# Four expert networks behind a graph attention: the products by pairs of experts, in two loops

**Profiler page.** The page is one execution under the profiler, slowest core; times in us unless marked ns, Lnnn a source line. Parts: engine busy times, 40 slices in busy tenths (PEclk is TensorE's granted clock), DMA queues, the critical chain, the costliest instruction groups (busy, mean ns, idle before and its releaser), DMA issues.

```text
span 1079.9 us, 15053 instructions
## 1 busy us (share of the span) xinstructions
PE 792.2 (73%) x4821; PEld 518.9 (48%) x4821; DVE 665.9 (62%) x1427; ACT 347.9 (32%) x528; POOL 173.5 (16%) x201
## 2 busy tenths in 40 slices
PE   4369910108989989989987887799489551787788
PEld 1212210107878878878842332544246331455567
DVE  3699778755656646646658677594674433330587
ACT  4321120004444535545532333510024221255340
POOL 5180010000000000000040000100003676720011
PEclk9589955558999999999999899999888876899699
DMA  8000000010000000000000000000010000100001
GB/s 307 0 1 1 1 0 0 2 79 2 2 1 0 0 0 0 0 0 0 0 1 1 0 0 0 2 1 1 2 42 16 7 7 7 7 3 0 3 1 79
DMA packets 11423, 15.51 MB, mean 14 GB/s; under 512 B 5569, under 2 KB 9153, under 8 KB 10993
## 3 DMA queue, kind: packets, MB, share of 16 engines
q1 hardware_dynamic: 8288, 13.87, 3.5%
q0 software_dynamic: 3088, 1.08, 1.4%
HBM read 10.35 MB, written 4.59 MB: 14 GB/s over the span
## 4 chain that ended last, share of the span: by engine, by line
PE 26%; DVE 14%; issue 9%; another core or an unknown queue 2%; ACT 2%; DVEq 1%; POOL 0%; DMA 0%; ACTq 0%; PEldq 0%; PEld 0%; POOLq 0%; SPq 0%
PE banks L1552 24%; DVE kept L1227 2%; DVE wide_buf L1187 1%; DVE wide_buf L1193 1%; PE banks L1833 1%; DVE tie L1191 1%; DVE kept L1290 1%; DVE T L865 1%; DVE round_k L1289 1%; PE banks L1585 1%; ACT wide_buf L775 1%; DVE T L853 1%; DVE shared L1398 0%; DVE wide_buf L1170 0%
## 5 line engine op out<-in xcount | busy, mean ns | idle before, releaser
L1136 DVE TENSOR_TENSOR wide_buf<-banks,small 128x1024 f32<-128x1024 f32 x72 | 88.1, 1224 | 117.9 <-ACT small L725 117.9
L1552 PE MATMUL banks<-wide_buf 128*128 128x256 f32 (+1 forms) x720 | 144.5, 348 | 0.0
L1552 PE MATMUL banks<-XP 128*128 128x32 bf16 (+1 forms) x1552 | 102.0, 213 | 40.2 <-DVE XP L990 27.4
L1552 PEld LDWEIGHTS banks<-XP 128*128 128x128 bf16 (+1 forms) x1552 | 101.6, 132 | 58.6 <-issue 29.3
L1552 PEld LDWEIGHTS banks<-wide_buf 128*128 128x128 f32 x720 | 122.3, 194 | 12.5
L1552 PE MATMUL banks<-T,XP 128*128 (+1 forms) x128 | 73.9, 707 | 51.9 <-issue 40.4
L1552 PE MATMUL banks<-taps_w,small 128*128 128x128 f32 x618 | 92.3, 296 | 20.4 <-issue 20.4
L1552 PEld LDWEIGHTS banks<-taps_w,small 128*128 128x128 f32 x618 | 85.6, 203 | 31.1 <-issue 21.4
L723 ACT ACTIVATE small<-banks,neg_x 128x512 f32<-128x512 f32 x72 | 49.5, 687 | 150.6 <-PE banks L1552 124.1
L588 POOL DMA_INDIRECT rows_g<-table_d,g_idx x88 | 85.2, 968 | 37.6 <-issue 33.4
L1552 PE MATMUL banks<-shared,sel 128*128 x216 | 60.4, 386 | 33.2 <-DVEq L1129 26.3
(11 more groups left out here) (338 smaller groups left out, 1144.7 us busy)
## 6 DMA issues: line engine op xcount, KB each, us to landing
wide_buf<-in_edges SPq DMA_DIRECT2D x2, 1536.0 KB, 14.3
generic_d<-generic SPq DMA_DIRECT2D x1, 2064.0 KB, 7.3
X<-in_x SPq DMA_DIRECT2D x4, 512.0 KB, 4.9
out_x<-X SPq DMA_DIRECT2D x4, 512.0 KB, 2.6
rows_g<-table_d,g_idx POOLq DMA_INDIRECT x88
wide_buf<-in_edges SPq DMA_DIRECT2D x2, 512.0 KB, 9.2
XP<-in_m_w SPq DMA_DIRECT2D x2, 512.0 KB, 4.8
taps_w<-in_w_dcn SPq DMA_DIRECT2D x1, 576.0 KB, 16.4
```

The source lines that it names most:

```text
L1136: nc.vector.tensor_tensor(near_w[s % RING], banks[:, 0:2, :], hat_x[:, h:h + 1, :].to_broadcast([P, 2, CHUNK]), ALU.mult).then_inc(w_done, 1)
L1552: return nc.tensor.matmul(o, l, r, start=start, stop=stop, **kw)
```

**Timings so far.**

- time, median of 3 runs: 1083.06 us (1079.92 to 1083.14)
- the profiled execution: its time: 1081.66 us
- the profiled execution: its span: 1079.9 us
- TensorE products busy: 792.2 us (73%)
- VectorE busy: 665.9 us (62%)
- ScalarE busy: 347.9 us (32%)
- GpSimd busy: 173.5 us (16%)
- mean granted TensorE clock: 0.871

**Computes.**

```python
e = jax.nn.leaky_relu(a_src[src] + a_dst[dst], negative_slope=0.2)
...
agg = jax.ops.segment_sum(msg, dst, num_segments=M).reshape(M, HEADS * NUM_EXPERTS) + b_gat
scores = _layernorm(agg, ln_gamma, ln_beta).reshape(M, HEADS, NUM_EXPERTS).mean(1)
...
topk_s, topk_i = jax.lax.top_k(scores, TOP_K)
w = jax.nn.softmax(topk_s, axis=-1)
out = jnp.zeros_like(x)
for ei in range(NUM_EXPERTS):
    g = jnp.where(topk_i == ei, w, 0.0).sum(-1)
    hh = jax.nn.gelu(x @ W1[ei] + b1[ei], approximate=False)
    out = out + g[..., None] * (hh @ W2[ei] + b2[ei])
```

**Patch.** The order of the turns becomes: experts 0 and 1 for all eight chunks in one loop, then experts 2 and 3 for the first six chunks in a second loop. The pairs of experts 2 and 3 of the last two chunks stand behind the loops, where the four experts of the last chunk stood. Within a pair both `hidden` come first, then both `expert_out`. On TensorE the first turn is written out, and the turning of `a_dst` now stands ahead of its first `expert_out`.

```diff
+        def pair_turn(i, e):
+
+            return e // 2 * (2 * CHUNKS) + 2 * i + e % 2
...
             def hidden(i, e):
-                v = EXPERTS * i + e
+                v = pair_turn(i, e)
                 act.wait_ge(my_ready, v + 1)
...
-            with act.Fori(0, CHUNKS - 1) as i:
-                hidden(i, 0)
-                for e in range(1, EXPERTS):
-                    hidden(i, e)
-                    expert_out(i, e - 1)
-                expert_out(i, EXPERTS - 1)
+            def pair(i, g):
+
+                hidden(i, 2 * g)
+                hidden(i, 2 * g + 1)
+                expert_out(i, 2 * g)
+                expert_out(i, 2 * g + 1)
+
+            with act.Fori(0, CHUNKS) as i:
+                pair(i, 0)
+            with act.Fori(0, CHUNKS - 2) as i:
+                pair(i, 1)
...
-            i = CHUNKS - 1
-            hidden(i, 0)
-            hidden(i, 1)
-            expert_out(i, 0)
+            i = CHUNKS - 2
+            hidden(i, 2)
+            hidden(i, 3)
+            expert_out(i, 2)
+            expert_out(i, 3)
             act.wait_ge(f_ask, 2)
             nc.scalar.activation(stat[:, 1, :], stat[:, 1, :], ACT.Sqrt, bias=eps[:, 1:2], scale=1.0 / HE).then_inc(f_exp, 1)
+            i = CHUNKS - 1
             hidden(i, 2)
-            expert_out(i, 1)
             hidden(i, 3)
...
             hidden(0, 0)
             hidden(0, 1)
-            expert_out(0, 0)
             pe.wait_ge(adst_ready, 1)
...
             last.then_inc(dst_turned, 1)
-            hidden(0, 2)
+            expert_out(0, 0)
             expert_out(0, 1)
-            hidden(0, 3)
-            expert_out(0, 2)
-            expert_out(0, 3)
-            with pe.Fori(1, CHUNKS - 1) as i:
-                experts(i)
+            with pe.Fori(1, CHUNKS) as i:
+                pair(i, 0)
+            with pe.Fori(0, CHUNKS - 2) as i:
+                pair(i, 1)
...
-            experts(CHUNKS - 1)
+            pair(CHUNKS - 2, 1)
+            pair(CHUNKS - 1, 1)
...
             for i in range(CHUNKS):
-                pe.wait_ge(my_done, 2 + EXPERTS * (i + 1))
+                pe.wait_ge(my_done, 2 + 2 * CHUNKS + 2 * (i + 1))
```

**Forecast.** The prediction took the expert work, not the gather beside it, to set the end. It summed 1083 + 5 (loop heads) + 0.6 (square root behind the loops) to about 1088 us, range 1056 to 1094.

**After the run.** The kernel now needs 0.85% more time.

The kernel became slower: 1090.95 us, the median of 15 runs (1083.89 to 1099.33), against 1082.03 us for the kernel before (1078.25 to 1084.06, 15 runs). The ratio is 1.0085, with a 95% interval of 1.0062 to 1.0107, so 0.85%, about 9 us. The profiled execution spans 1089.5 us against 1079.9.

A forecast was written before the change was run, and what follows sets the result against it.

The forecast's parts named there:

- The end of the loops is on the path: Expert loops' end, 994 us: VectorE stands 33.99 us for ScalarE's exponentials; up to 34 us to win, later end costs fully.
- The late copies stay, whatever the body's length: ScalarE's copies of expert outputs during the gather: 76.8 us of waits before 13 of them, expected unchanged.
- the strongest way to the other side: Half-long loop bodies lose most late-copy waits; gather's end at 962.7 sets about 1053 us; faster by over 0.3% given 0.32.
- Seven chunks' turns become fourteen pairs' turns of 8.2 us, about 5 us on the path: Expert loops: doubled loop heads at 1.05 us each add 7.4 us at most, about 5 on the path.
- 7.4 us at most: Expert loops: upper bound for the added loop heads, 7 x 1.05 us, part hidden behind late copies.
- Behind the loops about 0.6 us: Behind the loops: the square root for the gates follows two copies instead of one, about 0.6 us.

**Why the prediction was nearly right in time, and where its sum was not.**

Measured: 0.85% slower (1082.03 to 1090.95 us, ratio 1.0062 to 1.0107). The forecast was 1088 us, slower, and its direction and range hold. It expected 5.6 us more than the kernel before, and 8.9 us came. Its terms do not all hold.

**The main cause.** The change loses in two places, about equally: VectorE begins the last part of the attention 4.9 us later, and the span loses another 4.7 us behind that. The second place is the better shown. It lies behind the loops: the four experts left over now run by pairs between the small steps that lead to the gates, so ScalarE comes to the square root, to the exponential and to its last copy late, and VectorE, which sets the pace there, stands 4.0 us more for it (1.24 us, 1.60 instead of 0.43, and 1.61 us). With only the old order put back there the kernel took 1085.90 us, ratio 1.0041 (1.0007 to 1.0075), and the wait for the square root was gone. The other place is the loops: at each head of the first loop ScalarE loads the Gelu's table again, and three such heads behind the first now lie ahead of the eighth copy of an expert's output, where there was one. In its trace the changed kernel is 7.2 us behind at that copy (7.8 us in the trace of a second kernel with the same loops), and gets 2.7 us back later. Two loads more account for 2.3 us of that, at the 1.13 us that a load costs at a head; how the rest arises beside the gather is not shown. With the Gelu's table loaded once ahead of the loops the kernel took 1085.09 us, ratio 1.0031 (1.0009 to 1.0053), an interval that does not meet the changed kernel's. With both edits it stood at ratios of 1.0016 (0.9990 to 1.0043) and 0.9991 (0.9957 to 1.0025), on two chips, level with the kernel before within some 0.4%.

**"The end of the loops is on the path", any later end costing its full length: right.** VectorE waited 33.99 us for the exponentials behind the loops, and waits 41.55 us now; 4.9 us of that are the loops' later end, 2.64 us an earlier end of the gather, worth nothing.

**"The late copies stay, whatever the body's length": right.** They cost 76.8 us before and 73.9 us after, with bodies half as long. So the strongest way to the other side, 33 us faster, did not come. Its 1053 us lay outside the stated range, which began at 1056; a range that was to cover this way had to begin lower.

**"Seven chunks' turns become fourteen pairs' turns of 8.2 us, about 5 us on the path": the sum right by luck, its reason wrong.** The forecast took the 1.05 us at a loop's head for a price of every head. It is the price of the table's load. A pair with the load takes 8.32 us, but the second loop has no load, and its pairs take 7.19 us; loads go from seven to eight, not to fourteen. By these prices, and 15.33 us for a chunk of before, the forecast's "7.4 us at most" would have been 2.4 us. The rest of the 4.9 us in the trace may come from where the loads stand, all ahead of the gather's end; that is argued and not shown. That the loads weigh is shown by their removal, 5.9 us off the changed kernel. That they are the whole loss of the loops is not shown: the kernel before with its loads removed had a ratio of 0.9979 (0.9950 to 1.0007), two loops without loads and with the old order behind them 0.9991 (0.9957 to 1.0025), and a cost of some microseconds in the two loops themselves stays possible between these intervals. The order within the pairs costs little: alone in the one loop of before it made a chunk 15.52 us long instead of 15.33, 1.3 us for seven, and gave ratios of 1.0015 (0.9991 to 1.0039) and 1.0001 (0.9962 to 1.0040).

**"Behind the loops about 0.6 us": mis-sized.** This is the step that made the forecast low. It counted one copy more ahead of the square root. Measured: 4.7 us behind the loops in the traces, 4.0 us of it in waits that come from the order; the other 0.9 us is a stretch of summing products that runs ahead of those experts and varied from 9.42 to 10.72 us over all traces, whatever the order. In the old order a second product stood between the Gelus, and TensorE waited 0.95 us for the Gelu behind the table's change; in the order of pairs it waits 2.59 us, and this shifts the exponential and the last copy too. A short stretch where two engines take turns has to be walked through step by step, as a sum of copies hides it.

**What to carry to other kernels.**

Here a loop on ScalarE that was entered with another activation table loaded its own in every turn; one small activation ahead of the loop took this away (a chunk of the kernel before went from 15.33 to 14.20 us, though its time gained nothing clear of noise: ratio 0.9979, 0.9950 to 1.0007). Work that fills the gaps of a chain of small steps should keep its staggered order when it is regrouped: here a tidy order by pairs cost 4 to 5 us in 47. And before the body of a loop is made shorter, find out what its waits depend on: here they depended on another engine's DMAs.

On the loads the Trainium skill ("ScalarE activation tables: per-element evaluation and per-set limits", section "Table sets in the compiler and the runtime") says that the back end places them block by block. The traces agree: a load in each turn of the loop entered from a square root, none in the loop entered from Gelus.

**What the runs showed of the hardware that was not expected.**

- ScalarE's copies in the loops start late, by up to 10.9 us each in the trace of the kernel before and up to 13.8 us on another chip, only while GpSimd's indirect DMAs run. Without those DMAs (and with the attention on other numbers) no wait before a copy is over 1.2 us, the loops take 112.7 us instead of 182.5, and the kernel 1021.61 us instead of 1090.95. What in the DMAs holds ScalarE, GpSimd's issuing or the transfers, was not separated. The late copies are the largest cost on this stretch, and the change did not touch them.
- A table's load shows as 1.28 us, and the Gelu begins right behind it (837.30 + 1.28 to 838.60 us). The Trainium skill ("ScalarE: Activation LUTs", section "What ACT_TABLE_LOAD costs") gives 1283 ns, as measured here, and about 1380 ns more for a drain. These traces show no such drain, and the whole price of a load at a head was 1.13 us.
- The same kernel before took 1082.03 us on one chip and 1095.60 and 1096.34 us on others, and the spread of one kernel on one chip reached 16 us (1086.94 to 1103.07). A single trace cannot place 5 us in such a stretch; the part behind the loops, where the gather is over, repeats within 1.5 us.
